# Where GpSimd issues the eight row scatters of an attention block

## What was changed

Four of the eight scatters (batches 0 and 1) now stand ahead of the power for the next first norm; before, all eight stood behind it, mixed with state additions. The other four (batches 2 and 3) are carried over to the head of the following block, ahead of its first feature sum, for blocks 4 to 16; they use the other buffer, `1 - qp`, because they belong to the block before. The blocks from `STEPS` on issue batches 2 and 3 in their own block, after the state additions.

```diff
-                def scatter(b):
+                def scatter(b, p=qp):
                     if b == 0:
                         pool.wait_ge(slot_done, q + 1)
                         carry_wait(pool)
                     for t in range(2):
-                        G.indirect_dma_start(xg_dram, bass.IndirectOffsetOnAxis(ap=cur[:, qp, 2 * b + t:2 * b + t + 1], axis=0),
-                                             xn2[:, qp, b], None).then_inc(scat_out[qp], 16)
+                        G.indirect_dma_start(xg_dram, bass.IndirectOffsetOnAxis(ap=cur[:, p, 2 * b + t:2 * b + t + 1], axis=0),
+                                             xn2[:, p, b], None).then_inc(scat_out[p], 16)
...
+                if 4 <= c <= STEPS:
+                    for b in (2, 3):
+                        scatter(b, 1 - qp)
                 if fr:
                     feature(0)
...
                     low(2)
                     low(3)
+                if sc and c != STEPS + 1:
+                    scatter(0)
+                    scatter(1)
                 if nx and c >= 2 or c == 1:
                     rstd(i + 1, ve1, rs1, ln1_ve, ln1_rs)
-                if sc and c != STEPS + 1:
-                    scatter(0)
+                if c == STEPS + 1:
+                    scatter(1)
                 if bk:
                     state_add(1)
-                if sc:
-                    scatter(1)
-                if sc:
+                    state_add(2)
+                if sc and c >= STEPS:
                     scatter(2)
-                if bk:
-                    state_add(2)
-                if sc:
                     scatter(3)
                 if fr or c == 1:
                     v_low()
```

## The computation

```python
x = x + linear_attention(layernorm(x), Wq, bq, Wk, bk, Wv, bv, Wo, bo)   # elu(q)+1, elu(k)+1, running state
h = layernorm(x)
logits = h @ router_w.T
topk_logits, topk_idx = top_k(logits, 2); probs = softmax(topk_logits)
combine = zeros(T, 8).at[arange(T)[:, None], topk_idx].add(probs)
y = gelu(h @ w1[e].T + b1[e]) @ w2[e].T + b2[e]                          # each expert e
x = x + einsum('eth,te->th', y, combine)
```

## The kernel as it stood

| what | value |
| --- | --- |
| median of 3 runs | 1038.41 us (1033.39 to 1041.59) |
| profiled execution, its own time | 1039.79 us |
| its span | 1038.0 us |
| TensorE matmul busy, whole span | 955.7 us (92%) |
| VectorE busy | 774.3 us (75%) |
| ScalarE busy | 661.5 us (64%) |
| GpSimd busy | 626.9 us (60%) |
| stretch 280 to 320 us: TensorE / VectorE / GpSimd busy | 39.01 / 36.09 / 30.22 us of 40 |
| L1674, the scatters | 128 issues, 129.7 us busy, 1013 ns each |

### Profiler output for the unedited kernel

How to read it: one execution, slowest core, us unless ns; L and a number is a source line. 1 busy time by engine, 2 the same in 40 slices (tenths; PEclk the granted TensorE clock), 3 DMA queues, 4 the chain that set the end, 5 groups by cost and what they waited for, 6 DMA issues and landing times. The chain is left out here.

```text
span 1038.0 us, 32081 instructions
## 1 busy us (share of the span) xinstructions
PE 955.7 (92%) x10124; PEld 775.6 (75%) x10125; DVE 774.3 (75%) x2208; ACT 661.5 (64%) x1298; POOL 626.9 (60%) x564
## 2 busy tenths in 40 slices
PE   6769989999999999999998859898999999999995
PEld 3547768777777777777776638687999999999994
DVE  5668879888988898889887767456666666666663
ACT  8657867887788778877784435444555555555552
POOL 2125666787678667877684472436655656565655
PEclk9989999999999999999999989999999999999998
DMA  5925986557755765576545562435555555555554
GB/s 158 205 61 121 296 171 168 135 165 185 173 128 164 190 168 134 162 182 174 131 138 132 201 214 55 75 68 88 91 97 84 100 98 89 99 87 97 88 95 51
DMA packets 126352, 137.98 MB, mean 133 GB/s; under 512 B 12400, under 2 KB 119408, under 8 KB 125616
## 3 DMA queue, kind: packets, MB, share of 16 engines
q1 hardware_dynamic: 98112, 99.32, 39.0%
q0 software_dynamic: 25680, 35.01, 18.6%
q10 hardware_dynamic: 2464, 2.38, 0.7%
HBM read 71.08 MB, written 65.60 MB: 132 GB/s over the span
## 5 line engine op out<-in xcount | busy, mean ns | idle before, releaser
L1771 POOL DMA_INDIRECT out<-yt,to_token x135 | 216.1, 1600 | 176.0 <-DMA out<-yt,to_token 77.6
L1187 DVE SCALAR_TENSOR_TENSOR ahl<-pS,ahl 128x512 f16<-128x512 f32 x240 | 161.6, 683 | 49.1 <-ACT ahl L910 46.6
L910 ACT ACTIVATE ahl<-pS 128x512 f16<-128x512 f32 x240 | 141.8, 604 | 64.3 <-PE pS L592 62.5
L1674 POOL DMA_INDIRECT expert_in<-xn,cur x128 | 129.7, 1013 | 38.3 <-issue 34.1
L1110 ACT ACTIVATE g<-pS,b1s 128x256 f32<-128x256 f32 (+1 forms) x140 | 57.3, 462 | 94.0 <-PE pS L507 94.0
L507 PE MATMUL pS<-gT,w1s 128*128 128x256 f16 (+1 forms) x840 | 96.9, 272 | 4.8 <-DVE gT L1584 4.7
L589 PE MATMUL pS<-cbs 128*128 128x512 bf16 x240 | 91.7, 382 | 8.8 <-DMA kst<-qk_parts 8.5
L507 PE MATMUL pF<-w2s,ghl 128*128 x816 | 95.3, 273 | 2.4 <-issue 1.6
L1591 DVE TENSOR_TENSOR ghl<-g,ghl 128x1024 f16<-128x1024 f32 (+1 forms) x68 | 83.0, 1220 | 19.1 <-ACT ghl L1135 19.1
L507 PE MATMUL pF<-xT,was 128*128 128x512 f16 x384 | 94.1, 382 | 3.4 <-DVE xT L1192 2.9
L1636 POOL TENSOR_TENSOR rs<-ve,cfs 128x4 f32<-128x4 f32 x31 | 32.2, 1040 | 106.3 <-DVE ve L1157 106.2
(11 more groups left out here) (209 smaller groups left out, 2230.3 us busy)
## 6 DMA issues: line engine op xcount, KB each, us to landing
xg<-expert_in SPq DMA_DIRECT2D x64, 260.0 KB, 3.1
qk_parts<-qkhl SPq DMA_DIRECT2D x32, 512.0 KB, 2.9
qst<-qk_parts SPq DMA_DIRECT2D x96, 128.0 KB
kst<-qk_parts SPq DMA_DIRECT2D x48, 256.0 KB
xs<-x SPq DMA_DIRECT2D x16, 512.0 KB
xr<-x SPq DMA_DIRECT2D x16, 512.0 KB, 4.8
out<-x SPq DMA_DIRECT2D x16, 512.0 KB, 3.3
w1raw<-w SPq DMA_DIRECT2D x16, 256.0 KB, 5.3
```

The source lines that it names most:

```text
L910: nc.scalar.activation(ahl[:, b % 2, 0, n * 4 * C:(n + 1) * 4 * C], score_bank(fr, n)[:], ACT.Relu).then_inc(sc_hi, 1)
L1187: V.scalar_tensor_tensor(ahl[:, b % 2, 1, cols], score_bank(fr, n)[:], 0.0, ahl[:, b % 2, 0, cols], ALU.max, ALU.subtract).then_inc(sc_lo, 1)
L1674: G.indirect_dma_start(xg_dram, bass.IndirectOffsetOnAxis(ap=cur[:, qp, 2 * b + t:2 * b + t + 1], axis=0), xn2[:, qp, b], None).then_inc(s ...
L1771: G.indirect_dma_start(out, bass.IndirectOffsetOnAxis(ap=to_token[:, c % 2, s:s + 1], axis=0), yt[:, c % 2, s], None, compute_op=ALU.add). ...
```

## On the chip

New time over old: 1.0035, so close to no change.

| | before | after |
| --- | --- | --- |
| median of 39 runs each | 1038.41 us | 1042.22 us |
| range of the runs | 1033.26 to 1046.51 | 1036.1 to 1048.0 |
| ratio to before, 95% interval | | 1.0035 (1.002 to 1.0049) |
| span of the profiled execution | 1038.0 us | 1035.0 us |

The changed kernel is slower by 0.35%, small but clear of its interval. The two profiled executions stand the other way round (1035.0 against 1038.0 us), so the spans can't be used. One early block, measured between the same two transposes on TensorE, took 38.72 us before (140.82 to 179.54) and 34.69 after (142.22 to 176.91); the block ahead of it took 34.61 and 36.39. The cause of the 38.72 is a wait for the keys of about 3 us, which seven of the eight profiles here show and that of the changed kernel does not. So the loop has to be read block by block.

A forecast was written before the change was run, and what follows sets the result against it. The prediction took TensorE as the bound, kept the block's 34.2 us and added 0 to 4 us over 13 blocks for the key store, likeliest 1. It forecast 1039 us, 1030 to 1050 in 8 cases of 10.

The forecast's parts named there:

- the key store's delay: Behind the gap ahead of the power: key store up to 1.6 us later, leaving 0 to 0.3 us a block.
- GpSimd's order: Around the power: four scatters, about 5.1 us, fill the 5.22 us gap; power at most some 0.1 us later.
- moved idle time: From power to first feature sum: GpSimd's idle time only changes place, and the block's 34.2 us stay.
- TensorE sets the pace: Where the change acts: TensorE busy 39.01 of 40 us and all 2.00 us of the window, at full granted clock.
- The DMA term: Key store and following key loads: 0 to 0.3 us a block, over 13 blocks 0 to 4 us, likeliest 1.
- The rival that the store's delay reaches the scores in full: At the scores: 1.3 us in 13 blocks, time 1055 us; chance of slower by over 1%: 0.13.

## Review

### Why the prediction came out right, and for a reason it did not give

The time was forecast at 1039 us in a range of 1030 to 1050, within 1% of 1038; it came to 1042.22 us, 0.35% slower. The number held, and in part by luck: the sum allowed up to 4 us of loss for the key store's delay, and a loss of 3.81 us came, from another cause that was not in the sum.

**The main cause.** With its scatters moved ahead, GpSimd follows the power for the next norm directly with the 0.75 us addition to the state of batch 1, where a scatter stood before. VectorE's shift, four columns wide with both inputs in SBUF, falls under that addition: it takes 0.62 us (median of 13 blocks) and not 0.155 us. VectorE's score work behind it starts 0.46 us later, TensorE's next two score products start 0.16 and 0.32 us late, and the floor of a block (its length where nothing else disturbs it) rises from 33.99 to 34.32 us. In one of the 13 blocks the kernel before has the same hold-up. In the other twelve the 0.33 us are an estimate of 4.0 us, against 3.81 us between the medians. That the two are so near is not proof: in the one pair of profiles ten blocks took only 1.03 us more, because the waits for the keys were shorter after. With GpSimd made to wait for the shift, and nothing else changed, the shift took 0.145 us and the floor was 33.98 us; the time was 1.0011 and in a second run 1.0012 of the kernel before. With batch 1's addition moved up directly behind the power in the kernel before, and no scatter moved across the power, the shift took 0.529 us, the floor was 34.22 us and the time 1.0035 (1.001 to 1.006). With the shift reading its mean from PSUM, it took 0.144 us right beside the addition, the floor was 33.99 us and the time 1.0022 (1.0 to 1.0044). So the hold-up and the rise of the floor are shown; that they make the whole 0.35% is not.

The Trainium skill, "SBUF — State Buffer", "Who interferes with whom", says that a VectorE instruction with two SBUF inputs contends with a GpSimd instruction that reads SBUF. The Trainium skill, "SBUF — State Buffer", "Summary: rules for kernel authors", says that the second of the two to issue is blocked until the first has finished. The traces agree: a held-up shift started at 410.24 us, behind the addition's start at 409.99, and ended at 410.77 us where the addition ended at 410.74, and the shift with one SBUF input ran inside an addition in 0.14 us.

**GpSimd's order: right in its times, wrong in what it left out.** The prediction had the four scatters fill the 5.22 us gap, the power at most 0.1 us late, and the first feature sum where it was. In two blocks laid side by side the power was 0.04 us later and that sum 0.04 us earlier, counted from the block's transposes. The step that failed is the one that treated the rest as moved idle time ("GpSimd's idle time moves and the block's 34.2 us stay"). It followed how long each GpSimd instruction takes and when it can start, but not what each newly runs beside. No engine waits for the addition in the profile, and GpSimd itself is idle for 2.48 us behind it, so its new place looked free; what it cost stood on VectorE.

**TensorE sets the pace: right, and taken too lightly.** The prediction took from TensorE's 39.01 busy us of 40 that TensorE sets the pace, and looked at nothing on VectorE. But the two score products after the shift had only about 0.30 and 0.14 us to spare: VectorE's 0.46 us made them 0.16 and 0.32 us late. Where VectorE was 0.37 us late, with the addition moved up in the kernel before, they were 0.06 and 0.23 us late, which gives the same spare time. So a delay on an engine that is not the busiest became 0.33 us a block (0.32 there, the rest by the block's end).

**The DMA term: small, as forecast, and not the cause.** The prediction let the key store land up to 1.6 us later and left 0 to 0.3 us a block, likeliest 1 us in all. Per block the key loads waited 5.41 us for the store and not 5.25, 0.16 us more, and the waits of the scores for the keys summed to 0.4 us where they had been 3.1, in one profile each. The rival that the store's delay reaches the scores in full, 1055 us, did not happen. With the four scatters forward and none carried over, the waits for the keys were 4.3 us and the time 1.0062 (1.0037 to 1.0087); with four carried over and none forward the waits were 3.1 us, and in the changed kernel and its two repaired forms, which have both moves, 0.4 to 1.8 us. So both moves together seem to relieve the key loads, by single profiles.

**What stays open.** The shift does not explain every part. With the carry alone the shift was at 0.158 us and the floor at 33.99 us, yet the ratio was 1.0026 (1.0 to 1.0052). With the mean in PSUM it was 1.0022 (1.0 to 1.0044), and with GpSimd's wait 1.0011 and 1.0012, not under 1. Each is within its uncertainty of no loss, or a tenth or two of a per cent from outside the floor. The uneven waits for the keys are one candidate. TensorE's granted clock is another: the mean over the runs was 0.9779 with the mean in PSUM and 0.9781 with GpSimd's wait, where the kernel before had 0.9805 on that chip, and within each kernel the runs with the lower clock were mostly the longer ones. On the other chip the addition moved up (0.9784) and the four scatters forward alone (0.9791) lost 0.35% and 0.62% at nearly the clock of the kernel before (0.9791), so their loss is not the clock's. These runs do not settle the rest.

### What to carry to other kernels

When an instruction of GpSimd is moved, list what it newly runs beside on VectorE, above all the short instructions whose result someone waits for: here four columns took 0.62 us under an addition of 0.75 us. Where VectorE uses a result of GpSimd's at once, let GpSimd do something next that does not hold VectorE up (here the issue of a scatter), or let it wait, or give VectorE one of its inputs in PSUM. And where a kernel repeats a block, compare the floor of the block in two traces: here it showed 0.33 us clearly, while the two profiled spans pointed the wrong way by 3 us. The floor does not give the whole time, though: what disturbs the other blocks has to be added.

### What the hardware showed that was not expected

- A VectorE instruction of four columns with both inputs in SBUF took 0.53 to 0.62 us (medians) beside a GpSimd addition, and 0.14 to 0.16 us without it or with one input in PSUM. The addition itself was not slowed (0.75 to 0.77 us in all of them).
- The issue of an indirect DMA on GpSimd (1.04 us) did not hold up the shift: it started 0.04 us into one (446.43 and 446.47) and took 0.15 us.
- One added wait on GpSimd (0.48 us idle) cost nothing in the floor, since GpSimd waited right behind the addition anyway (2.48 us without the added wait, 1.61 us with it).
